# A recommendation layer: history turned in 32 x 32 blocks by VectorE and regrouped by DMAs, instead of turned by TensorE

## The edit

- `turn` and `take_turned` go. VectorE transposes `hist` in blocks of 32 x 32 (`flip_blocks`, two instructions of 128 x 1024 a step), and SyncE moves the blocks to their partitions with 16 DMAs of 64 KB within SBUF (`shuffle`), two steps ahead. `hT` has 128 columns where 125 were used, and three slots.
- `times_query` multiplies by `qn`, a query laid out in the same order, which ScalarE writes with 8 copies a step (`spread_query`).
- The mask is no longer made by GpSimd: two bfloat16 matmuls a step add it into the bank of the logits, and VectorE adds a per-row shift while it takes the maximum.
- The logits have two banks, and the softmax and the pooling come one step later in the chain (scores of n-1, pooling of n-2 in step n).
- `place_p` and `take_heads` move from VectorE to ScalarE; of the end of a block, GpSimd keeps only the power, and VectorE does the rest.
- History is loaded by one DMA of 1 MB a step, where two of 512 KB were used.

The core of the diff:

```diff
-            def turn(n, ab):
-                rows_ = per_set(n) * SJ
-                pe.wait_ge(ld_hist[n % RING][ab], 16 * (n // RING + 1))
-                at_least(pe, hT_ready, 2 * n + ab)
-                for c in range(C):
-                    for g in range(2):
-                        for j in range(J):
-                            x = 2 * g + j
-                            ins = pe.transpose(bank[c][:, x * rows_:(x + 1) * rows_],
-                                               hist[0:rows_, n % RING, 2 * ab + g, j, c * P:(c + 1) * P],
-                                               ident[0:rows_, 0:rows_])
-                ins.then_inc(turned, 1)
...
+            def flip_blocks(n):
+                dve.wait_ge(ld_hist[n % RING], 16 * (n // RING + 1))
+                if n >= 2:
+                    wait_shuffled(dve, n - 2)
+                for j in range(J):
+                    dve.transpose(view(flip, (n % 2) * K * SLOTS + j * G * T, [(J * G * T, C), (SLOTS, K), (1, G * T)]),
+                                  view(hist, (n % RING) * G * J * D + j * D, [(T, C * K), (J * D, G), (1, T)])
+                                  ).then_inc(flipped, 1)
...
+            def shuffle(n):
+                sp.wait_ge(flipped, J * (n + 1))
+                at_least(sp, layer2, n - 2)
+                for j in range(K):
+                    for i in range(K):
+                        sp.dma_start(hT[j * T:(j + 1) * T, n % 3, i, :, :, :, :].rearrange("p c j g t -> p (c j g t)"),
+                                     flip[i * T:(i + 1) * T, n % 2, j, :]).then_inc(shuffled[n % 3], 16)
...
+            for n in range(3, NS):
+                shuffle(n)
+                if n + RING - 3 < NS:
+                    load(n + RING - 3)
...
+            def times_query(n, c):
+                at_least(dve, layer1, n - 1)
+                dve.wait_ge(qn_ready, n + 1)
+                wait_shuffled(dve, n)
+                dims = [(SLOTS, K), (G * T, J), (1, G * T)]
+                dve.tensor_tensor(view(qhT, (n % 2) * K * SLOTS + c * J * G * T, dims),
+                                  view(hT, (n % 3) * K * SLOTS + c * J * G * T, dims),
+                                  view(qn, ((n % 2) * C + c) * K * G * T, [(G * T, K), (0, J), (1, G * T)]),
+                                  ALU.mult).then_inc(qhT_ready, 1)
...
+            # first_layer: 8 products of 512 columns (8 of 500 before)
+                for i in range(2 * C):
+                    c = i % C
+                    if i >= C:
+                        pe.wait_ge(qhT_ready, C * n + c + 1)
+                    x, slot = (hT, n % 3) if i < C else (qhT, n % 2)
+                    for j in range(J):
+                        ins = mm(into[j * A:(j + 1) * A, :], w1T[:, i, :],
+                                 view(x, slot * K * SLOTS + c * J * G * T + j * G * T, [(T, G), (SLOTS, K), (1, T)]),
+                                 i == 0, i == 2 * C - 1)
...
+            # logits_of: the mask as two products
+                if n < NF:
+                    mm(valid, to_row[:, :], view(mask_b, n * S, [(SJ, J), (0, E), (1, SJ)], GB), False, False)
+                    mm(valid, not_row[:, :], same_b[:, :], False, False)
...
+            # VectorE's step
+                if here(1):
+                    prelu2(n - 1)
+                if here(-2):
+                    flip_blocks(n + 2)
+                if here(-1) and n > 0:
+                    times_query(n + 1, 0)
+                if here(0):
+                    add_query(n)
+                    prelu1(n)
...
+                if here(1):
+                    mask_rows(n - 1)
...
+                if here(-1):
+                    times_query(n + 1, 1)
+                if here(1):
+                    invert_sums(n - 1)
```

More of the change, by code:

```diff
@@ L59, in rec_kernel @@
     E_LAST = 3
+    T = 32
+    K = P // T
     NF = B // (G * E)
@@ L94, in rec_kernel @@
         hist = sb("hist", [P, RING, G, J, D])
[L95 to L100, removed]
+        flip = sb("flip", [P, 2, K, SLOTS])
+        hT = sb("hT", [P, 3, K, C, J, G, T])
+        qhT = sb("qhT", [P, 2, K, C, J, G, T])
+        qn = sb("qn", [P, 2, C, K, G, T])
+        h1 = sb("h1", [P, G * P])
+        h2 = sb("h2", [P, J, 2, P])
+        log_t = sb("log_t", [P, J * W])
+        log_p = sb("log_p", [P, J * W])
         small = sb("small", [P, 6])
@@ L154, in rec_kernel @@
         is_row_last = sb("is_row_last", [P, G, E_LAST])
+        other = sb("other", [P, E])
+        other_last = sb("other_last", [P, E_LAST])
         to_row = sb("to_row", [GB, P], BF16)
         to_row_last = sb("to_row_last", [B_LAST, P], BF16)
-        picked = sb("picked", [P, NF * GB])
+        not_row = sb("not_row", [E, P], BF16)
+        not_row_last = sb("not_row_last", [E_LAST, P], BF16)
+        same = sb("same", [E, J, E, SJ])
+        same_b = sb("same_b", [E, J * W], BF16)
+        picked = query_n[:, 0:2, :].rearrange("p t d -> p (t d)")[:, 0:NF * GB]
         picked_last = sb("picked_last", [P, B_LAST])
@@ L191, in rec_kernel @@
         ld_query = [sem("ld_query0"), sem("ld_query1")]
[L192 to L197, removed]
+        ld_hist = [sem(f"ld_hist{k}") for k in range(RING)]
+        ident_ready, cleared, rows_made, half_made, same_made = (
+            sem("ident_ready"), sem("cleared"), sem("rows_made"), sem("half_made"), sem("same_made"))
+        query_turned, query_kept = sem("query_turned"), sem("query_kept")
         q_done, q_kept, u_done, u_ready = sem("q_done"), sem("q_kept"), sem("u_done"), sem("u_ready")
@@ L227, in rec_kernel, with wait_shuffled @@
         block = ctx.enter_context(nc.Block())
[L229 to L241, removed]
+        def wait_shuffled(engine, n):
+            engine.wait_ge(shuffled[n % 3], 16 * K * K * (n // 3 + 1))
@@ L269, in _ @@
             load_weight(wvT[:, :, :], wv_t, ld_late)
+            for n in range(4, RING):
+                load(n)
             for n in range(3, NS):
[L271 to L275, removed]
+                shuffle(n)
+                if n + RING - 3 < NS:
+                    load(n + RING - 3)
+            sp.wait_ge(y_ready, NB + 1)
+            sp.dma_start(out[B - R_LAST:B, :], y[0:R_LAST, :]).then_inc(last_stored, 16)
             sp.wait_ge(stored, 16 * NB)
@@ L322, in finish_block @@
-            def finish_block(t):
-                b0, b1 = BLOCKS[t]
-                side = slice(0, (b1 - b0) * GB)
+            pool.wait_ge(half_made, 1)
+            for t in range(NB + 1):
+                side = slice(0, (BLOCKS[t][1] - BLOCKS[t][0]) * GB if t < NB else R_LAST)
                 pool.wait_ge(z_moments, 2 * t + 2)
                 pool.tensor_tensor(rstd[side, 1:2], rstd[side, 0:1], minus_half[side, :], ALU.pow).then_inc(z_rstd, 1)
[L328 to L344, removed]
@@ L418, in first_layer @@
                 ins.then_inc(layer1, 1)
             def second_layer(n):
[L422 to L423 removed]
+                w = per_set(n) * SJ
+                pe.wait_ge(h1_ready, n + 1)
                 at_least(pe, h2_sum, n)
[L425 to L431 removed]
+                for r in range(2):
+                    for j in range(J):
+                        side = slice(j * A, (j + 1) * A)
+                        ins = mm(bank_view(SECOND + j, 0, [(P, 2), (1, w)], A, r * A), w2T[side, :],
+                                 view(h1, r * P, [(2 * P, 2), (1, w)], A, j * A))
@@ L450, in scores_of @@
+            def scores_of(n):
+                w = per_set(n) * SJ
+                pe.wait_ge(h2_ready, n + 1)
+                for x in range(2):
+                    ins = mm(bank_view(LOGITS + n % 2, 0, [(P, J), (1, w)], A, x * A),
+                             (w3_x if n < NF else w3_last)[:, :, :].rearrange("p r m -> p (r m)"),
+                             view(h2, x * P, [(2 * P, J), (1, w)]), False, True)
                 ins.then_inc(scores, 1)
@@ L831, in _ @@
-            keep_query()
-            rest_of_queries()
-            keep_q()
-            take_turned(0, 0)
-            take_turned(0, 1)
-            for i in range(H - 1):
-                keep_heads(i)
-            for n in range(NS + 1):
+                    place_p(n - 1)
+            keep_query()
+            act.wait_ge(query_kept, 2)
+            act.wait_ge(cleared, 7)
+            spread_query(0)
+            act.wait_ge(signs, 7)
+            keep_q(0)
+            keep_q(1)
+            keep_heads(0)
@@ L839, in _ @@
+            keep_heads(1)
+            spread_query(1)
+            keep_heads(2)
+            keep_heads(3)
+            for n in range(NS + 2):
                 step(n)
-            take_values(NB, bank[4], R_LAST)
+            take_values(NB, bank[SECOND], R_LAST)
         @block.vector
         def _(dve):
-            dve.wait_ge(ld_columns, 16)
-            for i, a in enumerate((a1_c, a2_c)):
-                dve.tensor_scalar(sign[:, i:i + 1], a[:, :], 1.0, 2.0, ALU.is_le, ALU.mult).then_inc(signs, 1)
@@ new lines, in add_query, with prelu1 @@
```

(115 more changed lines are left out.)

572 lines of the change are left out of this document (183 added, 389 removed).

## The computation

```python
act_in = concatenate([qe, history, qe - history, qe * history], axis=-1)   # qe: query over the 50 rows
h = prelu(act_in @ W1.T + b1, a1)            # 4D -> A = 64
h = prelu(h @ W2.T + b2, a2)                 # 64 -> 64
scores = (h @ W3.T + b3)[..., 0]
scores = where(mask, scores, -inf)
interest = einsum('bs,bsd->bd', softmax(scores), history)
q = (query @ Wq.T + bq).reshape(B, H, 1, HD)                     # H = 4, HD = 64
k, v = history @ Wk.T + bk, history @ Wv.T + bv                  # split into the same heads
logits = where(mask, einsum('bhqd,bhkd->bhqk', q, k) / sqrt(HD), -inf)
mha = einsum('bhqk,bhkd->bhqd', softmax(logits), v).reshape(B, D) @ out_w.T + out_b
z = concatenate([interest, mha], axis=-1) @ Wo.T + bo
z = (z - mean(z)) * rsqrt(var(z) + 1e-5) * ln_w + ln_b
return prelu(z, ao)
```

## Baseline

| | before |
|---|---|
| time, median of 3 runs | 279.61 us (279.44 to 279.98) |
| the profiled execution: its own time | 279.46 us |
| the profiled execution: span in the trace | 277.7 us |
| TensorE matmuls busy | 265.9 us (96%) |
| VectorE busy | 165.6 us (60%) |
| ScalarE busy | 110.2 us (40%) |
| GpSimd busy | 62.1 us (22%) |
| share of TensorE in the chain that ended last | 86% |
| granted TensorE clock, 25 to 240 us | 1.00 |
| moved by DMA | 30.61 MB, mean 110 GB/s |
| queue q1 (all the loads of history): moved, time of its packets | 29.00 MB, 31.7% of the 16 engines' span |

### Its profile

The page is one execution under the profiler, slowest core; times in us unless marked ns, Lnnn a source line. Parts: engine busy times, 40 slices in busy tenths (PEclk is TensorE's granted clock), DMA queues, the critical chain, the costliest instruction groups (busy, mean ns, idle before and its releaser), DMA issues.

```text
span 277.7 us, 5890 instructions
## 1 busy us (share of the span) xinstructions
PE 265.9 (96%) x2434; PEld 141.8 (51%) x2434; DVE 165.6 (60%) x365; ACT 110.2 (40%) x198; POOL 62.1 (22%) x88
## 2 busy tenths in 40 slices
PE   7899899999999999999999999999999999998992
PEld 7735345545544554554445455544554554455451
DVE  2976658537555754766567547655856566574633
ACT  2645354335334532542354334344543343353220
POOL 8100443000000005900000038200000194000540
PEclk9999999999999999999999999999999999999997
DMA  7999032440444124134431422544134020000000
GB/s 184 376 372 379 17 90 68 148 148 11 149 151 151 49 107 144 35 145 153 151 94 67 146 76 78 169 153 132 45 130 155 11 80 18 2 2 0 2 12 11
DMA packets 18189, 30.61 MB, mean 110 GB/s; under 512 B 2758, under 2 KB 4894, under 8 KB 18164
## 3 DMA queue, kind: packets, MB, share of 16 engines
q1 hardware_dynamic: 16174, 29.00, 31.7%
q0 software_dynamic: 272, 0.84, 0.9%
q10 hardware_dynamic: 1718, 0.41, 0.8%
HBM read 29.72 MB, written 0.52 MB: 109 GB/s over the span
## 4 chain that ended last, share of the span: by engine, by line
PE 86%; DVE 4%; issue 4%; POOL 3%; DMA 2%; SPq 0%; POOLq 0%; DVEq 0%
PE psum L377 66%; PE psum L393 16%; PE psum L494 3%; DMA wqT<-in_wq_t_dram 2%; PE psum L462 2%; DVE h L989 1%; POOL zn L329 0%; DVE heads L1030 0%; POOL y L338 0%; DVE qhT L982 0%; POOL rstd L327 0%; SPq L255 0%; POOL zn L340 0%; POOL zn L334 0%; DVE h L1003 0%
## 5 line engine op out<-in xcount | busy, mean ns | idle before, releaser
L758 ACT COPY hT<-psum 128x1000 f32<-128x1000 f32 (+1 forms) x52 | 50.9, 979 | 77.9 <-PE psum L393 77.0
L982 DVE TENSOR_TENSOR qhT<-hT,q_two 128x1000 f32<-128x1000 f32 (+1 forms) x52 | 62.1, 1195 | 11.3 <-ACT hT L758 8.9
L989 DVE TENSOR_TENSOR h<-psum,u 128x500 f32<-128x500 f32 (+1 forms) x26 | 17.4, 671 | 61.0 <-PE psum L377 61.0
L393 PE MATMUL psum<-ident,hist 125*128 125x125 f32 (+1 forms) x416 | 53.8, 272 | 0.0
L393 PEld LDWEIGHTS psum<-ident,hist 125*128 125x128 f32 (+1 forms) x416 | 44.5, 141 | 11.1 <-issue 10.9
L377 PE MATMUL psum<-hT,w1T 128*64 128x500 f32 (+1 forms) x208 | 48.7, 588 | 0.0
L377 PE MATMUL psum<-qhT,w1T 128*64 128x500 f32 (+1 forms) x208 | 47.3, 576 | 0.0
L317 POOL TENSOR_TENSOR masks<-other,own 128x250 f32<-128x250 f32 x25 | 16.7, 686 | 89.3 <-DVE small L1011 89.0
L377 PEld LDWEIGHTS psum<-qhT,w1T 128*64 128x64 f32 x208 | 14.9, 137 | 28.0 <-issue 25.9
L1003 DVE SCALAR_TENSOR_TENSOR h<-h,columns_c 128x500 f32<-128x500 f32 (+1 forms) x26 | 19.1, 735 | 15.8 <-ACT h L765 10.1
L377 PE MATMUL psum<-hist,p_w 125*32 125x256 f32 (+1 forms) x416 | 27.8, 385 | 0.3 <-DVE p_w L1022 0.2
(11 more groups left out here) (143 smaller groups left out, 248.5 us busy)
## 6 DMA issues: line engine op xcount, KB each, us to landing
hist<-in_history_dram SPq DMA_DIRECT2D x50, 512.0 KB, 4.7
hist<-in_history_dram SPq DMA_DIRECT2D x2, 300.0 KB, 3.8
query_n<-in_query_dram SPq DMA_DIRECT2D x2, 256.0 KB, 4.2
woT<-in_wo_t_dram SPq DMA_DIRECT2D x1, 512.0 KB, 11.9
rows_b<-in_rows_dram POOLq DMA_DIRECT2D x1, 384.0 KB, 6.3
out_dram<-y POOLq DMA_DIRECT2D x3, 120.0 KB, 4.9
w_n<-in_w_t_dram ACTq DMA_DIRECT2D x1, 256.0 KB, 5.2
wqT<-in_wq_t_dram SPq DMA_DIRECT2D x1, 256.0 KB, 6.0
```

Source lines behind the costliest of these rows:

```text
L393: ins = pe.transpose(bank[c][:, x * rows_:(x + 1) * rows_], hist[0:rows_, n % RING, 2 * ab + g, j, c * P:(c + 1) * P], ident[0:rows_, 0:ro ...
L758: act.copy(hT_of(n, ab), psum[:, 0:2, 0:width]).then_inc(hT_ready, 1)
L982: dve.tensor_tensor(view(qhT, ab * 2 * W, dims), view(hT, (n % 2) * C * 4 * W + ab * 2 * W, dims), q_two[:, :, at:at + count].unsqueeze(3) ...
L989: dve.tensor_tensor(h1[:, 0:count * SJ].rearrange("p (x s) -> p x s", s=SJ), bank[FIRST + n % 3][:, 0:count * SJ].rearrange("p (x s) -> p ...
```

## Timing with the edit

Slower: a run takes 24.8% more time than it did.

The changed kernel takes 349.0 us (median of 4 runs, 348.2 to 349.5), against 279.5 us before on the same chip: a ratio of 1.248 (95% interval 1.245 to 1.251). The prediction was 264 us, and its way to the slow side ended at 290 us. TensorE no longer sets the pace.

The account below looks back on a forecast made before the run. TensorE (7.4 us) and VectorE (7.7 us) were to bound a step of about 8.1 us, saving 22 us over 26 steps; less four block finishes of 1 us and about 3 us for start and end, net some 15 us: 264 us (249 to 284).

Parts of the forecast that it names:

- way to the slow side: SyncE's DMAs: if issue and landing do not fit between flip and multiplication, a step of about 9.3 us, near 290 us; slower 0.14.
- the price of an issue: SyncE's 17 issues a step: 0.33 us for a small DMA, 0.49 us for 512 KB, so 5.6 to 8.3 us.
- main sum: TensorE about 7.4 us, VectorE 7.7 us; both full, so about 8.1 us a step, 0.85 us less, 22 us over 26 steps.
- TensorE's step: 8.94 us, less about 1.9 us for two groups of transposes, plus 0.35 us for mask products and extra columns: about 7.4 us.
- two block transposes: VectorE's two transposes of 1,024 columns a step, estimated 2.5 us at the rate of the multiplications.
- finishing those blocks: Finishing of four output blocks, now on VectorE, an estimated 1 us each, set against the 22 us gain.
- The later first step and the longer end: About 3 us for a later first step (flip, 16 DMAs, landing) and one stage more at the end.
- The doubled bytes: Part of the DMA risk: the bytes moved double, on top of SyncE's issues and the landing; no separate size given.

## Review

### Why the prediction was wrong

The prediction said 264 us (249 to 284), faster with a chance of 0.84. The kernel takes 349.0 us, against 279.5 us before.

- **The main cause.** The change issues 16 DMAs a step (the pieces) from SyncE to move the turned blocks between partitions, and each issue holds SyncE for 0.626 us, 0.59 us of it the instruction itself. That is 10.0 us a step in a row, 10.4 us in the mean, more than a whole step before (9.8 us in the mean, 8.94 us where no block of the output is finished). With the load of history in the same row a step takes 12.0 us, and VectorE waits 98.8 us in all for the pieces. It is shown from three sides: with a quarter of the bytes in the same 16 pieces the kernel took 350.1 us, no less; with the same pieces and bytes, but half of them issued by GpSimd, it took 302.8 us; without the pieces it took 255.45 us.
- **The step that failed** is the price of an issue, and the comparison made with it. The prediction had 0.33 us from a store of 72 KB and 0.49 us from a load of 512 KB, multiplied them by 17 to 5.6 and 8.3 us, and left both out of its main sum, a step of 8.1 us set by TensorE and VectorE alone. Measured are 10.4 us for the 16 pieces and about 12 us for the whole row. A smaller DMA is not cheaper to issue here: a piece of 64 KB and one of 16 KB both cost 0.59 us, more than most loads of 1 MB (0.37 or 0.58 us). Even at its own upper price the row filled 8.3 of a step forecast at 8.1 us, before anything landed; that should have been the main case and not the rival with a chance of 0.14.
- **The slow side was named, but sized too small.** The prediction had a step of 9.3 us and 290 us if issue and landing did not fit; it did not say from which terms the 9.3 us came, and its range ended at 284 us, short of that rival. The measured step is 12.0 us: 10.4 us for the 16 issues, and about 1.5 us in which SyncE issues the load (0.4 to 0.6 us) and waits, the load for the pooling of an older step above all (19.0 us in all). With the loads moved to ScalarE the kernel took 331.8 us.
- **TensorE's step** was forecast at about 7.4 us without its transposes, and VectorE's at 7.7 us, "some tenths less" by overlap. Right: without the regrouping a step takes 7.49 us, better than the 8.1 us that were expected for two engines so full, and that kernel takes 255.45 us. The mean step, those that finish a block of the output included, went from 9.8 to 8.3 us there, 37 us over the run where 22 us were expected, less 4 us for finishing those blocks. The two block transposes were estimated at 2.5 us a step at the rate of the multiplications, and take 2.37 us. The Trainium skill, page "Vector Engine (DVE) Microarchitecture Reference", section "The reshape front-end and per-opcode configuration", says that this transpose sustains one element per cycle per lane; the trace agrees in kind, since 1,220 ns for 1,024 columns is the time of a plain product of the same size, 1,222 ns.
- **The later first step and the longer end.** The prediction took 3 us for both. The first multiplication starts at 24.0 us where it was 14.4 us, and from the start of the last one to the end of the span it is 22.8 us where it was 18.6 us: 13.8 us more. The kernel without regrouping has nearly the same two (22.7 and 22.8 us, 12.5 us more) and is fast all the same, so this cost stands beside the gain and not in its place. That 264 us lies only 9 us above the 255.45 us of that kernel is in part luck: the steps gained about twice what was expected, and start and end cost four times as much.
- **The doubled bytes** were named together with the issues as one risk. They are a second bound behind the first: a quarter of the bytes did nothing for the changed kernel (350.1 us), and with the issues halved and the loads on ScalarE it took 283.6 us instead of 307.7 us. Behind both stands the way of a piece from issue to landing: in that last kernel 4.7 us pass in the mean from the last issue to its landing, against 2.2 us in the changed kernel, and VectorE still waits 18.2 us in all.

The Trainium skill, page "DMA: Bandwidth & Descriptors", section "Issuing engines are not separate DMA queues", says that starting DMAs from several engines saves only the time that the sequencer takes to start them, "which is usually small relative to the DMA itself". The first half agrees with the runs here: what the split saved is that time, and the bytes went on sharing the engines. The second half holds for one piece (0.59 us to issue, 2.9 us in the median from issue to landing) and misleads for a step: the ways of the 16 pieces overlap each other, their issues on one queue do not. So issuing them takes 10.0 us a step, and the DMA engines are busy for only two thirds of that time although they carry 1 MB of history as well (share 0.67 from 158 to 170 us).

What stays open: of the 93.5 us that regrouping costs, the runs give 17 us to the load in SyncE's row, 46 us to issuing from one queue instead of two, and 24 us to the traffic that is felt once the issues are halved. These parts overlap and do not simply add up. A kernel with fewer, larger pieces was not tried, nor one in which VectorE writes its blocks a step earlier, and why an issue of a piece costs 0.59 us stays open.

### What to carry to other kernels

Count the DMAs a step and multiply by the time of one issue on the engine that issues them, before counting bytes: here 16 x 0.626 us was longer than the step, and the size of the pieces made no difference. A price taken from another kind of DMA in the same trace can be too low: the 0.33 and 0.49 us read before stood against 0.626 us for a piece, and 0.49 us was the dearest price in the sum. Work that is moved off the bounding engine onto a queue has to fit in that queue in a row, with the landing and with whatever else stands in its order; and a compute engine used as a second queue pays for each issue with its own time.

### What the runs showed of the hardware

- The time of an issue did not depend on the bytes while one queue issued all: 0.59 us median on SyncE for 64 KB and for 16 KB within SBUF, 32 partitions each, against 0.50 us on GpSimd (496 ns for both minimum and median). ScalarE took 5.02 us for eight. With three queues issuing, SyncE's issues were longer beside the full traffic (0.66 us in the mean, engines 67% busy) than beside a quarter of the pieces' bytes (0.60 us, 46%).
- In the changed kernel one of SyncE's issues took 1.0 to 1.8 us every 19 to 41 us, 12 of 416; with a quarter of the bytes it was 11 of 416. What they wait for was not found.
- Each of the three kernels whose GpSimd issued 208 DMAs more ended 8.3 us after the start of the last store instead of 2.1 us.
- With GpSimd issuing half of the pieces, the last of SyncE's eight landed 4.7 to 6.5 us after its issue began (means of three kernels; 4.7 us at 16 KB), where the last of 16 took 2.2 us in the changed kernel.
- TensorE's granted clock follows the new waits: 0.89 in the mean from 60 to 240 us of the changed kernel and 1.00 in the kernel without regrouping, where it has hardly any idle time. In one step of the changed kernel TensorE did nothing from 156 to 161 us; the clock was 0.81 in the mean of these 5 us, then at its lower level, 0.50 (1.2 GHz), for 4.3 us of work, and at 1.00 (2.4 GHz) from 166.4 us on. In the low stretch the eight products of the first half of a first layer took 3.24 us, where they take 1.94 us in the kernel without regrouping. The stretches (us from : to, length, then busy us of each engine, granted clock, share of the DMA engines, GB/s), the last of them a whole step:

```profile
156.00:161.00 5.00, 0.00 (x0) 0.00 (x0) 2.40 (x3) 0.00 (x0) 0.00 (x0) 0.81 0.62 176
161.20:165.50 4.30, 4.29 (x18) 1.89 (x20) 3.90 (x7) 3.52 (x14) 0.00 (x0) 0.50 0.95 232
166.40:169.70 3.30, 3.30 (x34) 1.35 (x34) 0.00 (x0) 0.00 (x0) 0.00 (x0) 1.00 0.35 84
158.00:170.00 12.00, 8.79 (x60) 3.65 (x64) 7.12 (x10) 3.77 (x15) 0.00 (x0) 0.72 0.67 177
```

What the lower clock adds to the time of the changed kernel was not measured; TensorE is 27% of its chain.
